# Output projection by tiles inside the tile loop, and the norm and MLP behind it by halves of 512 tokens

## What was changed

The output projection is done tile by tile, three slots behind the tile's own projection, from a ring of two tiles; its sum into `y` follows one slot later on VectorE. Bank 4 of PSUM, also a bank of the scores, holds its result, so it waits until VectorE has read the scores of the tile in work. The shift, the norm and the MLP go by halves of 512 tokens. The first half's norm and its first MLP unit are placed in slots 8 and 9; the other five units, the second half's norm and the two down products follow behind the loop. The first half of the next layer's input is shifted once the first half of `y` is done. The weights are loaded at other places: q, k and v at the end of the tile loop of the layer before, the projection's alone behind that layer.

The diff, cut to its core (TensorE's functions, then ScalarE's and VectorE's):

```diff
+        o_ring = ff[:, PAIRS - 1, :].rearrange("p (i h n) -> p i h n", i=2, h=PAIRS)
+        def unit(u):
+            c, j = u // len(CHUNKS), u % len(CHUNKS)
+            return c, j, CHUNKS[j], (2, 5) if u % 2 else (0, 1)
...
                 def project(i):
+                    if i % 4 == 0:
+                        pe.wait_ge(shifted.sem, shifted.at(li, i // 4 + 1))
+                        pe.wait_ge(copied.sem, copied.at(li, i // 4 + 1))
...
+                def project_out(i):
+                    pe.wait_ge(o_sb.sem, o_sb.at(li, i + 1))
+                    pe.wait_ge(s_sub.sem, s_sub.at(li, min(i + 3, NT)))
+                    if i:
+                        pe.wait_ge(y_tile.sem, y_tile.at(li, i))
+                    for hp in range(PAIRS):
+                        last = mm(ps[:, 4, 0:P], wo[:, hp, :], o_ring[:, i % 2, hp, :], start=(hp == 0), stop=(hp == PAIRS - 1))
+                    last.then_inc(wo_ps.sem, 1)
...
+                def up(u):
+                    c, j, (lo, n), banks = unit(u)
+                    if j == 0:
+                        pe.wait_ge(lnl_c.sem, lnl_c.at(li, c + 1))
+                    if u >= 2:
+                        pe.wait_ge(up_sb.sem, up_sb.at(li, u - 1))
...
                 for n in range(SLOTS):
                     if n < NT:
                         project(n)
+                    if n == NT:
+                        pe.wait_ge(rotated.sem, rotated.at(li, NT))
+                        turn_half(0, 0)
+                    if n == NT + 1:
+                        turn_back(0, 1)
...
+                        if n >= 4:
+                            pe.wait_ge(y_tile.sem, y_tile.at(li, n - 3))
                         mask_bank(n - 1, 4)
                         scores(n - 1)
+                    if n == NT + 1:
+                        pe.wait_ge(mlp_loaded.sem, mlp_loaded.at(li, 16))
+                        up(0)
...
-                pe.wait_ge(o_sb.sem, o_sb.at(li, NT))
-                for c in range(2):
-                    for hp in range(PAIRS):
-                        last = mm(ps[:, c, :], wo[:, hp, :], ff[:, hp, c * HALF:(c + 1) * HALF],
-                                  start=(hp == 0), stop=(hp == PAIRS - 1))
...
+                    if n >= 3:
+                        project_out(n - 3)
+                project_out(NT - 1)
+                next(aside, None)
+                up(1)
+                next(aside, None)
+                turn_half(1, 4)
+                up(2)
+                next(aside, None)
+                turn_back(1, 3)
+                next(aside, None)
+                down(0, 4)
+                next(aside, None)
+                up(3)
+                next(aside, None)
+                up(4)
+                next(aside, None)
+                up(5)
+                next(aside, None)
+                next(aside, None)
+                down(1, 3)
```

```diff
 # ScalarE
+                    if n == NT:
+                        rsqrt_of(1, li, lnl_mv, lnl_log, lnl_rstd, 0, 4, 1)
+                    if n == NT + 1:
+                        take_norm(0, 1)
...
+                    if n == NT + 1:
+                        gelu(0)
...
+                    if n == NT - 1:
+                        shift_mid(0)
+                next(aside, None)
+                shift_mid(1)
+                next(aside, None)
+                gelu(1)
+                gelu(2)
+                next(aside, None)
+                rsqrt_of(1, li, lnl_mv, lnl_log, lnl_rstd, 4, 8, 2)
+                next(aside, None)
+                take_norm(1, 3)
+                next(aside, None)
+                gelu(3)
+                next(aside, None)
+                if l + 1 < LAYERS:
+                    shift_next(0)
+                gelu(4)
...
 # VectorE
                 for n in range(SLOTS):
+                    if n >= 4:
+                        add_out(n - 4)
                     if n >= 2:
                         sums_of_weights(n - 2)
                     if n < NT:
                         sums_of_squares(n)
                         rotate(n)
+                    if n == NT:
+                        half_moments(0, 0)
...
+                    if n == NT:
+                        half_norm(0, 0)
+                    if n == NT + 1:
+                        gated(0)
...
+                add_out(NT - 2)
+                add_out(NT - 1)
+                copy_mid(1)
+                next(aside, None)
+                gated(1)
+                next(aside, None)
+                half_moments(1, 4)
+                gated(2)
+                next(aside, None)
+                half_norm(1, 4)
+                for _ in range(2):
+                    next(aside, None)
+                add_mlp(0, 4)
+                gated(3)
...
+                add_mlp(1, 3)
```

More of the change, by code:

```diff
@@ L190, in build @@
         p_att = big[:, 0:NT * T].rearrange("p (k t) -> p k t", k=NT)
-        ln_t = as_t(big)
-        ln_c = big[:, T:2 * T]
+        ln_t, ln_c = as_t(rot[:, 0, :]), rot[:, 1, :]
         gelus = big[:, 2 * T:2 * T + 3 * HALF].rearrange("p (i n) -> p i n", i=3)
         ff = sb("ff", [P, PAIRS, T])
+        o_ring = ff[:, PAIRS - 1, :].rearrange("p (i h n) -> p i h n", i=2, h=PAIRS)
         v_win = sb("v_win", [P, NT, HEADS, DH])
@@ L230, in build @@
         x_loaded = sig("x_loaded", 16)
-        lw_loaded = sig("lw_loaded", 48)
+        lw_loaded = sig("lw_loaded", 64)
         mlp_loaded = sig("mlp_loaded", 16)
@@ L298, in build @@
         o_ps, o_sb = sig("o_ps", NT), sig("o_sb", NT)
-        wo_half, wo_ps, y_mid = sig("wo_half"), sig("wo_ps", raised=1), sig("y_mid")
+        wo_ps, y_tile = sig("wo_ps", NT, raised=1), sig("y_tile", NT)
         shifted2, lnl_tp, lnl_stats, lnl_mv, lnl_log, lnl_rstd = (
-            sig("shifted2"), sig("lnl_tp"), sig("lnl_stats"), sig("lnl_mv"), sig("lnl_log"), sig("lnl_rstd"))
+            sig("shifted2", 2), sig("lnl_tp", 2), sig("lnl_stats", 2), sig("lnl_mv", 2), sig("lnl_log", 2), sig("lnl_rstd", 2))
         lnl_t, lnl_ps, lnl_c = sig("lnl_t", 2), sig("lnl_ps", 2), sig("lnl_c", 2)
         up_ps, gelu_sb, up_sb = sig("up_ps", UNITS), sig("gelu_sb", UNITS), sig("up_sb", UNITS)
-        down_ps, y_done = sig("down_ps", 2), sig("y_done", raised=1)
+        down_ps, y_done = sig("down_ps", 2), sig("y_done", 2, raised=1)
         block = ctx.enter_context(nc.Block())
@@ L330, in tokens, with load_qkv @@
                 return a[b].rearrange("(n p) c -> p n c", p=P)
+            def load_qkv(l):
+                sp.dma_start(layer_w[:, 0:INNER], layer_d[l][:, 0:INNER]).then_inc(lw_loaded.sem, 16)
+                sp.dma_start(layer_w[:, INNER:2 * INNER], layer_d[l][:, 2 * INNER:3 * INNER]).then_inc(lw_loaded.sem, 16)
+                sp.dma_start(layer_w[:, 2 * INNER:3 * INNER], layer_d[l][:, WQK_COLS:WQK_COLS + INNER]).then_inc(lw_loaded.sem, 16)
             def batch(b, more):
@@ L338, in batch @@
                     sp.wait_ge(wo_ps.sem, wo_ps.at(li, 0))
[L339 to L343, removed]
+                    sp.dma_start(layer_w[:, 3 * INNER:], layer_d[l][:, WQK_COLS + INNER:]).then_inc(lw_loaded.sem, 16)
                     for i in range(NT):
@@ L348, in batch @@
                             sp.dma_start(v_shift[0:DH, shift_slot(i + 1), :, :], v_win[DH:P, i, :, :]).then_inc(v_moved[i % 3].sem, 16)
+                        if i == 0:
+                            sp.wait_ge(y_done.sem, y_done.at(li, 0))
+                            sp.dma_start(mlp_w[:, :], mlp_d[l]).then_inc(mlp_loaded.sem, 16)
+                    if more or l + 1 < LAYERS:
+                        load_qkv((l + 1) % LAYERS)
                 sp.wait_ge(out_done.sem, out_done.at(b, 1))
@@ L352, in _ @@
             sp.dma_start(x_in[:, :, :], tokens(x_d, 0)).then_inc(x_loaded.sem, 16)
+            load_qkv(0)
             with sp.Fori(0, B - 1) as b:
@@ L534, in similarities @@
                     for f, (kf, qf) in enumerate([(e_b, e_a), (v_c, k_c)]):
-                        last = mm(ps[:, (n + 2) % 4, :], kf[:, kt * P:(kt + 1) * P], qf[:, c * HALF:(c + 1) * HALF],
+                        last = mm(ps[:, n % 4, :], kf[:, kt * P:(kt + 1) * P], qf[:, c * HALF:(c + 1) * HALF],
                                   start=(f == 0), stop=(f == 1))
@@ L622, in values, with turn_half, turn_back, down @@
                     last.then_inc(o_ps.sem, 1)
+                def project_out(i):
[6 more added lines that the diff above has]
+                    last.then_inc(wo_ps.sem, 1)
+                def turn_half(c, bank):
+                    pe.wait_ge(shifted2.sem, shifted2.at(li, c + 1))
+                    pe.wait_ge(copied2.sem, copied2.at(li, c + 1))
+                    for t in range(4):
+                        last = nc.tensor.transpose(ps[:, bank, t * P:(t + 1) * P], h_s[:, (4 * c + t) * P:(4 * c + t + 1) * P], ident)
+                    last.then_inc(lnl_tp.sem, 1)
+                def turn_back(c, bank):
+                    pe.wait_ge(lnl_t.sem, lnl_t.at(li, c + 1))
```

(167 more changed lines are left out.)

14 lines of the change are left out of this document (2 added, 12 removed).

## The program it belongs to

```python
def _layer(x, wqkv, qs, ksc, wo, lg, lb, w1, b1, w2, b2):   # DIM 128, HEADS 8, DIM_HEAD 64, HID 341
    h = shift_token(x)                    # channels 64..127 taken from the token before
    q, k, v = jnp.split(h @ wqkv, 3, axis=-1)
    ...
    q, k = rotary_xpos(l2norm(q) * qs, l2norm(k) * ksc)
    o = local_attention(q, k, v)          # windows of 64 tokens, each sees itself and the one before
    x = x + o @ wo
    h = shift_token(x)
    h = (h - mu) / jnp.sqrt(var + 1e-05) * lg + lb
    a, g = jnp.split(h @ w1 + b1, 2, axis=-1)
    x = x + (a * jax.nn.gelu(g, approximate=False)) @ w2 + b2
    return x
for l in range(2):
    x = _layer(x, ...)
```

## The kernel as it stood

| | |
|---|---|
| time, median of 3 runs | 3186.68 us (3179.69 to 3191.78) |
| the profiled execution: its time, its span | 3190.27 us, 3188.5 us |
| TensorE busy | 2448.1 us, 77% |
| VectorE busy | 1965.3 us, 62% |
| ScalarE busy | 1705.1 us, 53% |
| GpSimd busy | 868.0 us, 27% |
| chain that ended last | TensorE 30%, issue 29%, VectorE 17%, GpSimd 12%, ScalarE 12% |
| mean granted TensorE clock | 0.885 of full speed |

### One profiled run, no edit

How to read it: one execution, slowest core, us unless ns; L and a number is a source line. 1 busy time by engine, 2 the same in 40 slices (tenths; PEclk the granted TensorE clock), 3 DMA queues, 4 the chain that set the end, 5 groups by cost and what they waited for, 6 DMA issues and landing times.

```text
span 3188.5 us, 42784 instructions
## 1 busy us (share of the span) xinstructions
PE 2448.1 (77%) x15888; PEld 1375.5 (43%) x15888; DVE 1965.3 (62%) x3331; ACT 1705.1 (53%) x2880; POOL 868.0 (27%) x452
## 2 busy tenths in 40 slices
PE   4588687877888778876888768788687887878786
PEld 2254344543535435443444434444344443445443
DVE  5546585576746767466673676736677466763564
ACT  4446465564656645465454755547455374653452
POOL 0114051231503315032240424204152040511441
PEclk9799798997999889998899988898888998889898
DMA  1000000100010010100001001010010100101110
GB/s 60 11 27 16 24 21 2 48 13 27 19 33 18 10 31 16 34 17 22 21 13 34 21 19 24 9 38 21 15 28 6 41 19 21 24 2 37 29 28 12
DMA packets 47157, 72.59 MB, mean 23 GB/s; under 512 B 6224, under 2 KB 22992, under 8 KB 46672
## 3 DMA queue, kind: packets, MB, share of 16 engines
q1 hardware_dynamic: 46928, 69.57, 8.3%
HBM read 33.90 MB, written 4.19 MB: 12 GB/s over the span
## 4 chain that ended last, share of the span: by engine, by line
PE 30%; issue 29%; DVE 17%; POOL 12%; ACT 12%; SPq 0%; POOLq 0%; DMA 0%; ACTq 0%; DVEq 0%
PE ps L535 6%; POOL work L1419 4%; POOL work L1415 4%; PE ps L547 3%; POOL work L1423 3%; PE ps L678 2%; PE ps L387 2%; DVE den L1316 2%; ACT L734 2%; ACT work L734 2%; PE ps L619 2%; ACT big L734 2%; PE ps L684 2%; PE ps L609 1%; DVE ssq L1301 1%
## 5 line engine op out<-in xcount | busy, mean ns | idle before, releaser
L734 ACT ACTIVATE big<-ps 128x512 f32<-128x512 f32 x896 | 492.5, 596 | 483.1 <-PE ps L609 171.3
L1419 POOL TENSOR_TENSOR work<-work,big 128x1024 f32<-128x1024 f32 x128 | 303.9, 2374 | 1558.9 <-DVE big L1296 1558.9
L1415 POOL TENSOR_TENSOR work<-work,rden 128x1024 f32<-128x1024 f32 x128 | 251.9, 1968 | 587.3 <-DVE rden L1318 587.3
L1316 DVE TENSOR_REDUCE den<-work 128x8 f32<-128x1024 f32 x128 | 155.6, 1216 | 274.7 <-ACT work L734 274.7
L1301 DVE TENSOR_REDUCE ssq<-big 128x16 f32<-128x1024 f32 x128 | 154.1, 1204 | 162.8 <-ACT big L734 162.8
L1423 POOL TENSOR_TENSOR work<-work,rn 128x1024 f32<-128x1024 f32 x128 | 249.2, 1947 | 10.0
L609 PE MATMUL ps<-const,work 128*128 128x128 f32 x1024 | 153.7, 296 | 85.1 <-POOL work L1415 84.9
L678 PE MATMUL ps<-big,mlp_w 128*128 128x512 f32 (+1 forms) x384 | 201.8, 670 | 10.5 <-DVE ff L1353 10.2
L619 PE MATMUL ps<-big,v_shift 128*64 128x64 f32 x2048 | 164.2, 238 | 45.7 <-ACT big L734 45.7
L619 PEld LDWEIGHTS ps<-big,v_shift 128*64 128x64 f32 x2048 | 148.0, 151 | 113.7 <-issue 112.9
L585 PE MATMUL ps<-const,work 128*128 128x128 f32 x1024 | 148.4, 293 | 56.1 <-POOL work L1423 56.1
(11 more groups left out here) (216 smaller groups left out, 5228.0 us busy)
## 6 DMA issues: line engine op xcount, KB each, us to landing
v_shift<-v_win SPq DMA_DIRECT2D x240, 128.0 KB, 2.3
mlp_w<-in_mlps SPq DMA_DIRECT2D x16, 533.0 KB, 4.5
layer_w<-in_layers SPq DMA_DIRECT2D x32, 256.0 KB, 3.5
layer_w<-in_layers SPq DMA_DIRECT2D x16, 512.0 KB, 5.3
x_in<-in_x SPq DMA_DIRECT2D x8, 512.0 KB, 4.7
out<-work SPq DMA_DIRECT2D x8, 512.0 KB, 3.7
big<-in_table SPq DMA_DIRECT2D x1, 2048.0 KB, 9.8
front_w<-in_front SPq DMA_DIRECT2D x1, 1408.0 KB, 5.7
```

Source lines behind the costliest of these rows:

```text
L734: return nc.scalar.activation(out, in_, func, **more)
L1316: nc.vector.tensor_reduce(den[:, i % 2, :], by_row(p_win[:, i % 2, :]), axis=AX, op=ALU.add).then_inc(p_sum.sem, 1)
L1415: add(p, p, each(rden[:, i % 2, :], P), ALU.mult).then_inc(p_norm.sem, 1)
L1419: add(rot[:, i % 2, :], rot[:, i % 2, :], rot_sin, ALU.add).then_inc(rot_sum.sem, 1)
```

## Measured

New time over old: 0.982, so faster.

The changed kernel takes 3129.12 us (median of 4 runs, 3127.92 to 3129.88) against 3186.10 us of the kernel before in the same job. The ratio is 0.982, with an interval of 0.980 to 0.984: faster by 57 us, and 24 us above the upper end of the forecast range of 2930 to 3105 us. The profiled execution has a span of 3127.2 us and a mean granted clock of 0.897.

The account below looks back on a forecast made before the run. The prediction saw a 40 us serial tail in each of 16 layers, and TensorE near its path's limit in the tile loop: 290 us saved, 110 given back, net 180 less, 3010 us, between 2930 and 3105.

Parts of the forecast that it names:

- 18 us saved in each of 16 tails: Serial tail after each layer's tile loop: cut from 40 to 43 us to 23 to 25, about 290 us in all.
- the front steps in a tail have room, by the busy times: Tails beside the next batch's front part: its ten slots of front work fit, TensorE being busy 32 of 42 us.
- the new tail's own chain of 23 to 25 us: Work left behind the last tile: small projection, second half's norm, table loads, three up units, second down product, sums: 23 to 25 us.
- as long: Tail beside the next batch's front part, 43 us, judged as long as the last layer's 40 us.
- the tile loop pays for the projection, 7 us a layer: Tile loop, TensorE in order: 0.9 us of projection in each of eight tiles plus a VectorE wait; 110 us in all.
- an early wait for VectorE: Tile loop: TensorE's wait for VectorE moves ahead of the next tile's q and k; priced with the projection at 7 us a layer.
- The strongest way to a slower end: Early projection: TensorE waits for VectorE 2.5 us or more in 128 tiles; with table loads gives back 350 us, ending at 3250.

## Looking back

### Why the prediction was right in direction and wrong in size

The forecast was 3010 us, between 2930 and 3105: faster by 180 us, against 57 measured. It priced 18 us saved in each of 16 tails, 290 us, and 110 us given back in the tile loops.

- **The main cause of the measured outcome.** The change shortens the 16 serial tails behind the tile loops by 121 us (688.6 to 567.2) and lengthens the loops by 72 (1930.9 to 2002.5); the passages from a batch's first layer to its second give 10 more. The tails gave 121 us and not 290 because the next batch's front steps, which every engine runs between its own steps, hold up a new tail more than an old one: it takes 36.8 us on average in batches 1 to 7, and 25.9 in the last batch, which has none. With no front steps in the tails of either kernel ("quiet tails" below), the change is worth 178 us (3396.0 against 3217.8 us), and its tails take 27.0 us. Removing them also puts other steps into the second layers' loops, so the 178 us are not their price alone.
- **The step that failed: that the front steps in a tail have room, by the busy times.** The forecast took a tail of 43 us, with front steps, less the new tail's own chain of 23 to 25 us without any, and saved 18 us in each of 16; 7.6 were saved on average. It also read 43 us beside the front part as "as long" as the last layer's 40. The chain was sized nearly right: 25.9 us in the last batch, and 25 to 29 with quiet tails. But front steps add 9.9 us to each of 14 tails, 138 us in all, and had added 4.5 us to each before.

  That VectorE is busy for only 20 of 42 us says nothing of where its idle time lies. Each engine's program has a fixed order, so a front step that comes up while the chain waits on another engine is free, and one that comes up just ahead of a chain step delays it.

  The largest case is not a step of the tail but one of the loop's last slots, VectorE's range reduction in the second layers. In the kernel before it ran under the projection for 1024 tokens (7.0 us of TensorE), and the last sum ended 10.6 us after the last attention output, against 10.8 with quiet tails. The change took that matmul stretch away and left the step where it was: the last sum, of 0.3 us, now ends 9.3 us after the last attention output, against 2.4 with quiet tails. These 7 us in each of seven tails (2.3 of them by way of the PSUM bank named below) are some 50 of the 75 us by which the front steps' price rose (138 less 63). Another 28 us lie behind that sum, where front steps now cost 7.5 us in a first layer (6.0 before) and 5.6 in a second (3.1 before); ahead of it the first layers give 3 us back. One part of them is shown: the second half's rstd comes 4.5 us after its moments, behind the sines and two table loads, and TensorE waits 7.1 us there, against 4.0 with quiet tails.
- **That the tile loop pays for the projection, 7 us a layer.** Right in direction and too high: 72 us instead of 110. The part of the price that stood for an early wait for VectorE was wrong, as the old kernel with these waits alone was no slower (3180.8 us against 3184.9). The matmuls carry most of the cost: with them and the waits added to the old kernel, the loops grew by 55 us. A tile's projection took 1.3 us of TensorE on average, where 0.9 was forecast, but not all of it lengthened the loop.
- **The strongest way to a slower end,** a wait of 2.5 us for VectorE at each of 128 tiles, did not come. A related wait did, at one place only: the last tile's projection shares a PSUM bank with the tile before and waits until VectorE has added that one, 62 us in 16 tails. With another bank for the last tile the kernel took 3077.7 us, about 51 less. Of these, 37 us lie in the tails, and what the clock has of them was not separated; 15 lie in the loops, where no cause is shown.
- **What the forecast did not price.** TensorE's own order: the first half's down product, which was ready, stood behind transposes that waited for the second half's norm. With it ahead of them the kernel took 3096.6 us, about 33 less. The second layers' tails kept almost nothing of this (37.8 to 37.6 us): their last three units started 2.9 us earlier and took 2.8 us longer, at a lower clock.
- **The table loads** rose by 25 (232 to 257, counting both lines that issue them), 32 us of ScalarE's time. No run took them away, so their share is not shown.

### What to carry to other kernels

When two pieces of work are woven together by fixed slots, the idle share of an engine in a stretch does not say that the second piece fits: it fits where the first one waits for something long. Whoever shortens the long steps of one piece has to place the other piece's steps anew, and can measure what they cost by running both kernels with those steps taken out. Taking steps out moves those behind them, so the stretches ahead have to be read too: here the dearest step stood in the loop's last slots, ahead of the tail. And when a chain is cut into halves, look on each engine for ready work that stands behind an instruction which waits for the other half; here one such place, the down product, gave about 33 us. A shared PSUM bank that made the last tile wait for VectorE gave about 51 when it was undone, in a run of its own.

### What the runs showed of the hardware

A short wait of TensorE cost more than its length here. In the second layer's tail of the changed kernel TensorE was busy for 0.37 us of the 6 us up to 2421, and the 6 us behind have a mean granted clock of 0.54, so mostly the lower level, 1.2 GHz (columns as in the earlier trace rows):

```profile
2415.00:2421.00 6.00, 0.37 (x3) 0.39 (x3) 5.26 (x10) 2.80 (x4) 0.00 (x0) 0.89 0.00 0
2421.00:2427.00 6.00, 6.00 (x17) 3.61 (x17) 3.97 (x8) 3.87 (x6) 0.00 (x0) 0.54 0.01 3
```

The up unit in it takes 3.62 us; at a clock of 1.00, in the changed kernel with quiet tails, the same four matmuls take 1.88. The Trainium skill ("TensorE: Matmul & The Clock Gate", section "What's actually happening") says that the clock gate has two states, 1.2 and 2.4 GHz, and is in the lower one after idling. The traces agree: the granted clock is 0.54 behind this idle stretch and 1.00 in the same tail's last units.

This can make a repair worth less than it looks. With the first half's down product ahead of the transposes that wait for the second half's norm, the low clock (0.50) came later, in the last three units: the same twelve matmuls took 8.14 us instead of 5.39.
